# Attention in a conv-attention-experts kernel: in odd steps the side work of the next unit ahead of the apply products

### What does this kernel compute?

```python
Z = einsum('bhld,bhle->bhlde', v, k) * kv_norm_scale     # k, v normalized
gates = square(relu(Z.reshape(B, H, L, h*h) @ wg_w.T + wg_b)) + EPS
Z_scan = cumsum(gates[..., None] * Z, axis=2)
g_scan = cumsum(gates, axis=2)
attn_weights = Z_scan / (g_scan + EPS) * (1.0 + silu(softmax_weights))
ctxt = einsum('bhld,bhlde->bhle', q, attn_weights)
return linear(ctxt, wo_w, wo_b)
```

### Which lines change?

In TensorE's program the apply products of the odd steps move from ahead of `side(i)` to behind it. Pair products, grow products and the programs of the other engines stay. In steps 14 and 15 `side(i)` holds nothing for TensorE.

```diff
                             mm.then_inc(pe_b.done(f"grow{s}"), 1)
-                        else:
-                            q = s // 2
-                            if s == 0:
-                                pe.wait_ge(pool_a.sem, pool_a.upto(t, "spaced"))
-                            if k == 0:
-                                pe.wait_ge(act_b.sem, act_b.upto(t, f"before{q - 1}") if q else ...)
-                            pe.wait_ge(dve_b.sem, dve_b.upto(t, f"sz{s}"))
-                            pe.sem_inc(passed, 1)
-                            for m in range(2):
-                                for col in range(4):
-                                    ...
-                                    mm = nc.tensor.matmul(before_ps[...], spaced[...], sz[:, s % 2, g], ...)
-                            mm.then_inc(pe_b.done(f"apply{s}"), 1)
                     side(i)
+                    if b and i % 2:
+                        q = s // 2
+                        if s == 0:
+                            pe.wait_ge(pool_a.sem, pool_a.upto(t, "spaced"))
+                        if k == 0:
+                            pe.wait_ge(act_b.sem, act_b.upto(t, f"before{q - 1}") if q else ...)
+                        pe.wait_ge(dve_b.sem, dve_b.upto(t, f"sz{s}"))
+                        pe.sem_inc(passed, 1)
+                        for m in range(2):
+                            for col in range(4):
+                                ...
+                                mm = nc.tensor.matmul(before_ps[...], spaced[...], sz[:, s % 2, g], ...)
+                        mm.then_inc(pe_b.done(f"apply{s}"), 1)
```

More of the change, by code:

```diff
@@ L1322, in turn @@
                             mm.then_inc(pe_b.done(f"grow{s}"), 1)
-                        else:
-                            q = s // 2
-                            if s == 0:
-                                pe.wait_ge(pool_a.sem, pool_a.upto(t, "spaced"))
-                            if k == 0:
-                                pe.wait_ge(act_b.sem, act_b.upto(t, f"before{q - 1}") if q else act_b.last_turn(t, f"before{blocks - 1}"))
-                            pe.wait_ge(dve_b.sem, dve_b.upto(t, f"sz{s}"))
-                            pe.sem_inc(passed, 1)
-                            for m in range(2):
-                                for col in range(4):
[L1333 to L1336, removed]
-                            mm.then_inc(pe_b.done(f"apply{s}"), 1)
-                    side(i)
+                    side(i)
+                    if b and i % 2:
[3 more added lines that the diff above has]
+                        if k == 0:
+                            pe.wait_ge(act_b.sem, act_b.upto(t, f"before{q - 1}") if q else act_b.last_turn(t, f"before{blocks - 1}"))
+                        pe.wait_ge(dve_b.sem, dve_b.upto(t, f"sz{s}"))
+                        pe.sem_inc(passed, 1)
+                        for m in range(2):
+                            for col in range(4):
+                                g = 2 * col + m
+                                at = ((im * 2 + blk) * GB + g) * 2 * GROUP + (0 if m else GROUP)
+                                mm = nc.tensor.matmul(before_ps[32 * col:32 * col + 32, k], spaced[:, p, k, at:at + 2 * GROUP], sz[:, s % 2, g],
+                                                      start=(m == 0), stop=(m == 1), skip_group_check=True)
+                        mm.then_inc(pe_b.done(f"apply{s}"), 1)
             schedule(pe, turn)
```

### What does the profiler show before the change?

The page is one execution under the profiler, slowest core; times in us unless marked ns, Lnnn a source line. Parts: engine busy times, 40 slices in busy tenths (PEclk is TensorE's granted clock), DMA queues, the critical chain, the costliest instruction groups (busy, mean ns, idle before and its releaser), DMA issues. The chain is left out here.

```text
span 3994.8 us, 109680 instructions
## 1 busy us (share of the span) xinstructions
PE 3280.0 (82%) x44204; PEld 2597.1 (65%) x44204; DVE 2508.3 (63%) x4181; ACT 1751.4 (44%) x2837; POOL 1889.3 (47%) x816
## 2 busy tenths in 40 slices
PE   4699999995799999992888888888887547788887
PEld 2399999992499999990444444444444546677776
DVE  5566767663566767662576877876878454445454
ACT  3566666663566666661333333333332112233332
POOL 6466766660266667661233333333333068633333
PEclk9899999998899999996889888888888559999999
DMA  5254444446344444449600000000000544433333
GB/s 190 80 118 89 107 103 97 105 97 223 89 98 99 98 107 98 98 97 237 125 17 33 17 23 28 17 22 29 17 23 17 211 160 99 88 56 57 56 58 49
DMA packets 138740, 342.77 MB, mean 86 GB/s; under 512 B 26096, under 2 KB 92016, under 8 KB 120304
## 3 DMA queue, kind: packets, MB, share of 16 engines
q1 hardware_dynamic: 90272, 257.02, 25.1%
q0 software_dynamic: 29472, 49.63, 6.3%
q10 hardware_dynamic: 18480, 28.75, 3.1%
HBM read 191.28 MB, written 94.11 MB: 71 GB/s over the span
## 5 line engine op out<-in xcount | busy, mean ns | idle before, releaser
L1136 POOL TENSOR_TENSOR at_pair<-at_q,at_v 128x1024 f32<-128x1024 f32 (+15 forms) x256 | 355.6, 1392 | 703.8 <-PE at_paired L1306 703.7
L633 POOL TENSOR_SCALAR sa_hy<-sa_hy 128x2048 f32<-128x2048 f32 x66 | 502.1, 7607 | 380.3 <-ACT sa_hy L733 380.3
L663 PE MATMUL sa_out<-sa_A,cl_v_table 128*128 128x128 f32 x4224 | 526.6, 281 | 7.1 <-issue 4.4
L710 PE MATMUL sa_pairs<-sa_hx_own,sa_ahy 128*64 128x128 f32 x8192 | 499.9, 275 | 4.6 <-issue 2.5
L663 PEld LDWEIGHTS sa_out<-sa_A,cl_v_table 128*128 128x128 f32 x4224 | 490.1, 193 | 20.3 <-issue 3.9
L836 DVE COPY sa_A<-sa_pairs 128x1024 f32<-128x1024 f32 x256 | 313.4, 1224 | 268.1 <-PE sa_pairs L710 268.1
L710 PEld LDWEIGHTS sa_pairs<-sa_hx_own,sa_ahy 128*64 128x64 f32 x8192 | 445.0, 138 | 5.1 <-issue 5.0
L1764 POOL DMA_INDIRECT out<-ffn_res,ffn_xt x142 | 238.5, 1680 | 368.4 <-DMA out<-ffn_res,ffn_xt 292.5
L721 ACT COPY sa_scores<-sa_singles 128x512 f32<-128x512 f32 x528 | 281.3, 586 | 217.8 <-PE sa_singles L657 217.8
L630 POOL TENSOR_TENSOR sa_hx<-cl_ramp,cl_where 128x2048 f32<-128x2048 f32 x66 | 240.9, 3651 | 247.4 <-POOLq L239 180.1
L682 PE MATMUL sa_singles<-sa_scores,sa_hy_t 128*64 128x64 f32 x8192 | 287.5, 228 | 53.0 <-ACT sa_hy_t L740 44.4
(11 more groups left out here) (311 smaller groups left out, 5880.6 us busy)
## 6 DMA issues: line engine op xcount, KB each, us to landing
sa_wy<-rows_y SPq DMA_DIRECT2D x136, 512.0 KB, 6.3
sa_hx_own<-sa_hx SPq DMA_DIRECT2D x264, 256.0 KB, 4.6
slots<-in_c_empty ACTq DMA_DIRECT2D x1, 18815.0 KB, 110.6
ffn_xt<-slots SPq DMA_DIRECT2D x142, 132.5 KB, 2.1
ffn_all_w<-in_f_experts ACTq DMA_DIRECT2D x2, 4632.0 KB, 18.9
gn_x<-in_x_in SPq DMA_DIRECT2D x8, 1024.0 KB, 9.2
pr_x<-in_x_in SPq DMA_DIRECT2D x16, 512.0 KB, 4.4
base<-pr_base SPq DMA_DIRECT2D x16, 512.0 KB, 2.9
```

Of the source, the lines that this page charges most:

```text
L633: return nc.gpsimd.tensor_scalar(buf, buf, 1.0, 1.0, ALU.min, ALU.subtract)
L663: mm = nc.tensor.matmul(out_ps[:, 0:P], v_table[:, x], A[:, x], start=(x == 0), stop=(x == HS - 1), skip_group_check=True)
L710: mm = nc.tensor.matmul(pairs[64 * h:64 * h + 64, k % 2, j * P:(j + 1) * P], ahy[:, a], hx_own[:, :, a * SIDE + h * HS:a * SIDE + h * HS + ...
L1136: nc.gpsimd.tensor_tensor(dst, q_part, v_part, ALU.mult).then_inc(pool_b.done(f"pair{i}"), 1)
```

### What were the times without the change?

| what | value |
|---|---|
| median of 3 runs | 4003.81 us (3985.74 to 4007.34) |
| profiled execution | 3996.56 us, span 3994.8 us |
| busy in the span | PE 3280.0 us (82%), DVE 2508.3 (63%), POOL 1889.3 (47%), ACT 1751.4 (44%) |
| apply products | 2048, from 1939.9 to 3092.3 us |
| 2400 to 2600 us of the span | PE 161.82 us busy, DVE 153.15, POOL 72.30, ACT 66.72; granted clock 0.88 |

### Faster or slower?

Run time went up by 1.6%.

The changed kernel takes 4063.48 us (median of 4 runs, 4055.58 to 4067.5) against 4004.87 us before; ratio 1.0155, 95% interval 1.0129 to 1.0181. The profiled execution has a span of 4053.9 us against 3994.8 us. From the first pair product of the first unit to that of the last, 15 units later, the attention takes 3099.00 - 1927.99 = 1171.0 us; before it took 3044.04 - 1930.29 = 1113.8 us. So 57 of the 59 us lie there, 3.8 us a unit.

What follows compares the result with a forecast made beforehand. TensorE and VectorE were taken to set the pace in turns. Losses of 1.8 + 1.0 = 2.8 us a unit over 15 units gave 42 us, less a few for VectorE slack, plus a few for clock: 4043 us, range 4015 to 4068.

Steps and rivals of the forecast that it cites:

- each wait only grows, and the products come behind it: Steps 1, 3 and 7: side work's release times don't depend on the apply products, which then add 3 x 0.6 = 1.8 us.
- Steps 1 and 3: Variance sums wait for the squares, query projection waits behind the products; moved products add 0.6 us in each step.
- Step 7: Second flip of the values waits 0.65 us; the wait grows and the products behind it add 0.6 us a unit.
- a few us: Allowance on top of 42 us for units where a longer gap prolongs the low clock; in no step's term.
- Step 11: Gate sums wait whatever stands ahead; products follow, 1.0 us more a unit, passed by step 12's pair products to VectorE.
- Steps 5, 9 and 13: Steps 5 and 13 neutral; what step 9 loses is taken up by VectorE's lateness in step 11.
- The strongest way to the other side: Products' waits outside step 15, 19 us, vanish with no wait growing: 3985 us; faster by over 0.5% given 0.04.

### Why the direction was right and one term was a third of its size

**The main cause.** The forecast was 4043 us, 39 us more; 4063.48 us were measured, 59 us more and close to the upper end of the range, 4068 us. In steps 1, 3, 7 and 11 TensorE's side work waits for VectorE or ScalarE, and the apply products, 0.6 us in steps 1, 3 and 7 and 1.08 us in step 11, had run inside these waits. Put behind the side work they leave the waits empty and come on top. In step 7 the emptied gap, 1.72 us in place of two of 0.44 and 0.65 us, also brings the granted clock down for the work behind it; that was shown by filling the gap, as told below. Moving the products in step 7 alone made the kernel 0.78% slower (attention 34 us longer), moving them in steps 1, 3 and 11 alone 0.91% (35 us), and in steps 5, 9 and 13 alone nothing (ratio 0.9998). The whole change lengthened the attention by 57 us and the kernel by 1.55%.

**The step "each wait only grows, and the products come behind it" held.** The variance sums' wait went from 0.77 to 1.37 us, the query projection's from 2.47 to 3.06, the second value flip's from 0.65 to 1.72, the gate sums' from 0.94 to 3.36. What releases them is VectorE's work (for the query projection and the flip its reading of a PSUM bank) or ScalarE's squares; nothing of that depends on whether the products have run. TensorE did not pass the waiting piece. The Trainium skill states this for matmuls ("PSUM — Partial Sum Buffer", section "Engine vs sequencer instructions": they start and complete in program order), and the trace agrees: in the changed kernel VectorE had copied out the state for the products of step 11 by 2378.77 us, in the middle of a wait of 3.36 us for the gates, and they started only at 2382.62 us, behind the last gate sum.

**Steps 1 and 3 were sized nearly right, in part by luck.** Forecast 1.2 us a unit, measured 1.34 us in steps 1 to 3. With the products moved in steps 1, 3 and 11 alone, the same steps grew by 1.86 us: the query projection behind the wait ran at the low clock for longer, with a mean of 916 ns a product against 813 ns in the whole change and 799 ns before. The forecast had no term for that.

**Step 7 is the term that was mis-sized.** Forecast 0.6 us, measured 2.0 us in steps 7 and 8. These 1.4 us are more than the whole miss of 3.7 - 2.8 = 0.9 us a unit; step 11, sized too large, hid most of the rest. The forecast put the possible loss of clock into "a few us", and so into none of the terms. The pair product behind the gap took 0.88 us in every unit before and 1.35 to 1.56 us after in 14 of the 15 that have the gap; the granted clock was 0.72 in the 6 us around one such pair product and 1.00 where it stayed up. With four products whose result nobody reads put into the gap, the pair product took 0.88 us again in all 15 units with the filler, steps 7 and 8 cost 0.57 us, which is the pure exposure, and the attention was 24.6 us shorter. So of the 57 us some 25 are the clock behind step 7 and what followed from it, and the rest, 33 us, is what emptied waits and the other steps' clock cost together; no run parts these two.

**Step 11 was sized too large.** Forecast 1.0 us, passed on to VectorE in full; steps 11 to 14 grew by 0.39 us. Step 11 itself grew, by 0.86 us, but steps 12 to 14 gave back 0.47 us. Part goes with the clock: in the one unit of each kernel that was looked at, the granted clock fell to 0.50 behind step 11's pair product, and in the changed one most of the wait of 3.36 us lies in that low stretch. The flips of the gate product, which come later in it, took 23.5 us in all before and 20.4 us after. That the one follows from the other was not taken apart by a run.

**Steps 5, 9 and 13, forecast neutral, were.** Moved there alone, the products changed the kernel's time by nothing (ratio 0.9998). Step 9's row flips wait 0.23 us longer, and the wait for VectorE in step 11 is shorter by as much.

**The strongest way to the other side did not come.** It had the products' waits outside step 15 vanish without another growing, and priced them at 56.0 - 16 x 2.31 = 19 us. The 56.0 us are of a stretch with only 14 turns of step 15, so it was 56.0 - 14 x 2.33 = 23 us. They did nearly vanish: the products waited 21 us less. But the four side groups waited 64.5 us more.

### What carries over to other kernels?

On an engine that works in program order, work that is ready belongs ahead of a piece that waits for another engine, as steps 1, 3, 7 and 11 show and steps 5, 9 and 13, where the side work hardly waits, do not contradict: before swapping two pieces, look at which of the two has the later release, and not at how long one of them waited. A short piece in the middle of a wait cost nothing here, and in step 7 it kept the clock up as well; when a swap makes one TensorE gap of two, look at the duration of the same instruction behind the gap in every unit.

### What did the runs show of the hardware?

Adding TensorE work made the program faster: four products of 128x128 by 128, 1.06 us, in a gap of 1.72 us took the attention from 1171.0 to 1146.4 us, since the work behind the gap ran at the full 2.4 GHz (granted clock 1.00, 0.88 us for the pair product) and not at 1.2 GHz (granted clock 0.50, 1.56 us). The Trainium skill tells this clock as one that is low by default and released by activity ("TensorE: Matmul & The Clock Gate", section "What's actually happening"); the filler run agrees in direction, 0.88 against 1.56 us.

The clock fell behind the gap and not in it. In the changed kernel, microsecond by microsecond, the granted clock was still 1.00 through the gap that ended at 2363.94 us, 0.87 from 2364 to 2365 us, 0.50 from 2365 to 2368 us, while TensorE was working without a pause, and 0.92 from 2368 to 2369 us.

The same gap does not always bring the clock down: in the changed kernel the gap of 1.72 us ahead of 2363.94 us was followed by the low level, the one ahead of 2439.93 us, as long, was not. With step 7 alone moved, the clock fell in all 15 units that have side work (1.56 us for the pair product each time). What decided in the single unit stays open.
